# Row gathers of the first expert tiles, the two stores of a tile, and the place of the router product in a fused GNN and mixture-of-experts kernel

## The diff under test

The two buffers of the low weight halves (`stage_l`), free by then, serve as row buffers three and four for tiles 0 to 3; there are four token buffers and four semaphores to match. VectorE copies the token numbers of tiles 0 to 3 at the start of the last row tile. GpSimd issues the gathers of tiles 0 to 3 ahead of the next to last scatters, and those of tiles 4 and 5 right behind these, ahead of the first store. A tile's two stores wait together for the stores of the tiles before, and no longer the second for the first. The router product stands behind the first half of the low pass.

```diff
--- before.py
+++ after.py
@@ -126,7 +126,7 @@
         stage = sb("stage", [P, 2, CH])
         stage_h = sb("stage_h", [P, 2, CH], F16)
         stage_l = sb("stage_l", [P, 2, CH], F16)
-        xg = [stage_h[:, b, :].rearrange("p (s d) -> p s d", s=SUB) for b in range(2)]
+        xg = [a[:, b, :].rearrange("p (s d) -> p s d", s=SUB) for a in (stage_h, stage_l) for b in range(2)]
         y_out = [stage[:, b, 0:SUB * D].rearrange("p (s d) -> p s d", s=SUB) for b in range(2)]
         y32 = [stage[:, b, SUB * D:2 * SUB * D].rearrange("p (s d) -> p s d", s=SUB) for b in range(2)]
         b2 = sb("b2", [P, E, D])
@@ -205,7 +205,7 @@
         tile_row = sb("tile_row", [1, TILES], I32)
         listed = sb("listed", [P, TILES, SUB, 2], I32)
         mark = sb("mark", [P, HE])
-        tok = [sb(f"tok{b}", [P, SUB], I32) for b in range(2)]
+        tok = [sb(f"tok{b}", [P, SUB], I32) for b in range(4)]
         dest = [sb(f"dest{b}", [P, SUB], I32) for b in range(2)]
         gate = [sb(f"gate{b}", [P, SUB]) for b in range(2)]
 
@@ -237,7 +237,7 @@
         w_in = [sem(f"w_in{b}") for b in range(2)]
         table_put = sem("table_put")
         listed_in = [sem(f"listed_in{b}") for b in range(2)]
-        xg_in = [sem(f"xg_in{b}") for b in range(2)]
+        xg_in = [sem(f"xg_in{b}") for b in range(4)]
         y_put = sem("y_put")
         consts = sem("consts")
         pads_ready = sem("pads_ready")
@@ -319,6 +319,11 @@
                 return stage_h[:, v, :], stage_l[:, v, :]
             return tuple(W_mats[:, 2 * (c // NCH) + half, h, v * CH:(v + 1) * CH] for h in range(2))
 
+        def row_buffer(m, b):
+
+            j = 2 * m + b
+            return j if isinstance(j, int) and j < 4 else b
+
         def chunks_of(t):
 
             return [t] if t < 4 else [4, 5] if t == 4 else [t + 1] if t < NT - 1 else []
@@ -487,28 +492,31 @@
 
             def gather(m, b):
 
-                j = 2 * m + b
-                waits_apart(pool, (tok_ready, j + 1), (xt_ready, j - 1))
-                if isinstance(j, int) and j < 2:
+                j, k = 2 * m + b, row_buffer(m, b)
+                if isinstance(j, int) and j < 4:
+                    pool.wait_ge(tok_ready, j + 1)
                     pool.wait_ge(rows_out, 32 * 2 * EQ)
                     pool.wait_ge(wsplit_out[b], 32 * (E - HE) * NCH // 2)
+                elif isinstance(j, int) and j < 6:
+                    waits_apart(pool, (tok_ready, j + 1), (xt_ready, j - 3))
+                else:
+                    waits_apart(pool, (tok_ready, j + 1), (xt_ready, j - 1))
                 if isinstance(j, int) and j == EARLY:
                     pool.wait_ge(rows_out, 32 * NPAIR)
                     pool.wait_ge(pads_out, 16 * 2 * SUB)
                 early = isinstance(j, int) and j < EARLY
                 for s in range(SUB):
-                    pool.indirect_dma_start(xg[b][:, s, :], None, xn_rows[0:EQ * 4 * P, :] if early else xn_rows,
-                                            bass.IndirectOffsetOnAxis(tok[b][:, s:s + 1], 0)
-                                            ).then_inc(xg_in[b], 16)
+                    pool.indirect_dma_start(xg[k][:, s, :], None, xn_rows[0:EQ * 4 * P, :] if early else xn_rows,
+                                            bass.IndirectOffsetOnAxis(tok[k][:, s:s + 1], 0)
+                                            ).then_inc(xg_in[k], 16)
 
             def put(m, b):
 
                 j = 2 * m + b
-                waits_apart(pool, (y_ready, j + 1))
+                waits_apart(pool, (y_ready, j + 1), (y_put, 16 * SUB * j))
                 for s in range(SUB):
                     if isinstance(m, int) and m == LAST:
                         pool.wait_ge(y_ready, j + 1 + s)
-                    waits_apart(pool, (y_put, 16 * (SUB * j + s)))
                     pool.indirect_dma_start(out, bass.IndirectOffsetOnAxis(dest[b][:, s:s + 1], 0),
                                             y_out[b][:, s, :], None, compute_op=ALU.add
                                             ).then_inc(y_put, 16)
@@ -521,13 +529,13 @@
 
             gather(0, 0)
             gather(0, 1)
-            scatter(EQ)
             gather(1, 0)
             gather(1, 1)
+            scatter(EQ)
+            gather(2, 0)
+            gather(2, 1)
             put(0, 0)
-            gather(2, 0)
             scatter(EQ + 1)
-            gather(2, 1)
             put(0, 1)
             step(3)
             with pool.Fori(4, LAST) as m:
@@ -979,9 +987,10 @@
             def tokens(m, b):
 
                 j = 2 * m + b
+                j, k = 2 * m + b, row_buffer(m, b)
                 wait(dve, listed_in[b], 16 * (m + 1))
-                wait(dve, xg_in[b], 16 * SUB * m)
-                dve.tensor_copy(tok[b][:, :], listed[:, bass.ds(j, 1), :, 0].rearrange("p a s -> p (a s)")
+                wait(dve, xg_in[k], 0 if isinstance(j, int) and j < 4 else 16 * SUB * (m - 1))
+                dve.tensor_copy(tok[k][:, :], listed[:, bass.ds(j, 1), :, 0].rearrange("p a s -> p (a s)")
                                 ).then_inc(tok_ready, 1)
 
             def h_parts(m, b):
@@ -1049,6 +1058,9 @@
                 counts(t)
                 if t > 0:
                     make_low(t, 1)
+                if t == NT - 1:
+                    for j in range(4):
+                        tokens(j // 2, j % 2)
                 if t % 2 and t >= 3:
                     rows_low((t - 3) // 2)
                 if t % 4 == 2 and t >= 6:
@@ -1074,27 +1086,22 @@
                     weight_low(c)
                 if t == NT - 3:
                     early_tiles()
-                if t == NT - 1:
-                    tokens(0, 0)
-                    tokens(0, 1)
             residual(NT - 1)
             variances(NPAIR - 1)
             list_places(NQ - 2)
-            tokens(1, 0)
             norm_rows(NPAIR - 1)
+            tokens(2, 0)
             h_parts(0, 0)
-            tokens(1, 1)
+            tokens(2, 1)
             rows_low(NPAIR - 1)
             less_max(NQ - 1)
             h_parts(0, 1)
             first_choice(NQ - 1)
             outputs(0, 0)
             second_choice(NQ - 1)
-            tokens(2, 0)
             h_parts(1, 0)
             list_places(NQ - 1)
             late_tiles()
-            tokens(2, 1)
             outputs(0, 1)
             h_parts(1, 1)
             outputs(1, 0)
@@ -1231,11 +1238,11 @@
                 high_pass(q, r, 0)
                 spread_scales(q, r)
                 high_pass(q, r, 1)
+                low_pass(q, r, 0)
                 if r == 1 and not first:
                     router(2 * q - 1, 1, q - 1)
                 if r == 3:
                     router(2 * q, 0, q)
-                low_pass(q, r, 0)
                 low_pass(q, r, 1)
 
             def body(q):
@@ -1277,7 +1284,8 @@
 
             def x_turn(m, b):
                 j = 2 * m + b
-                wait(pe, xg_in[b], 16 * SUB * (m + 1))
+                k = row_buffer(m, b)
+                wait(pe, xg_in[k], 16 * SUB * (1 if isinstance(j, int) and j < 4 else m))
                 early = isinstance(j, int) and j < EARLY
                 bank = early_xT if early else xT[b]
                 wait(pe, xs_ready, j if early else j - 1)
@@ -1286,7 +1294,7 @@
                         for c in range(DC):
                             at = h * DC * TT + c * TT + s * P
                             ins = pe.transpose(bank[:, at:at + P],
-                                               xg[b][:, s, h * D + c * P:h * D + (c + 1) * P], ident16[:, :])
+                                               xg[k][:, s, h * D + c * P:h * D + (c + 1) * P], ident16[:, :])
                 ins.then_inc(xt_ready, 1)
 
             def second(m, b, banks=None):
```

## What the kernel has to compute

```python
def gnn(cur, inc0):                       # N = 4096 nodes, D = 256
    head = (inc0 > 0).astype(f32)
    head = head / max(sqrt(sum(head * head, -1)), 1e-12)
    inc = inc0 + head
    return (inc @ cur) / sum(inc, -1)

def ffn(x):                               # E = 8 experts, K = 2, DFF = 1024
    probs = softmax(x @ router_w.T)
    w, idx = top_k(probs, 2)
    w = w / (sum(w, -1) + 1e-9)
    h = relu(einsum('lc,efc->lef', x, w1) + b1)
    y = einsum('lef,ecf->lec', h, w2) + b2
    return sum(take(y, idx) * w, 1)

x = x + gnn(layernorm(x), adj)
return x + ffn(layernorm(x))
```

## The kernel as it stood

| | before |
|---|---|
| median of 3 runs | 1012.77 us (1011.01 to 1013.6) |
| the profiled execution | 1013.56 us, span 1011.8 us |
| TensorE matmul busy | 921.8 us (91%) |
| VectorE / ScalarE / GpSimd busy | 738.5 / 626.0 / 305.9 us |
| TensorE busy in 100 to 480 us | 369.0 of 380 us |
| TensorE busy in 520 to 640 us | 94.5 of 120 us |
| TensorE busy in 700 to 980 us | 280.0 of 280 us |
| VectorE and ScalarE busy in 100 to 480 us | 351.6 and 338.3 of 380 us |

### Profiler output for the unedited kernel

How to read it: one execution, slowest core, us unless ns; L and a number is a source line. 1 busy time by engine, 2 the same in 40 slices (tenths; PEclk the granted TensorE clock), 3 DMA queues, 4 the chain that set the end, 5 groups by cost and what they waited for, 6 DMA issues and landing times.

```text
span 1011.8 us, 25076 instructions
## 1 busy us (share of the span) xinstructions
PE 921.8 (91%) x8452; PEld 814.0 (80%) x8453; DVE 738.5 (73%) x1526; ACT 626.0 (62%) x834; POOL 305.9 (30%) x239
## 2 busy tenths in 40 slices
PE   0789999999999999999996797999999999999993
PEld 0478888888888888888885686898889899888883
DVE  5889989899998999989994563555555565665561
ACT  4799888898888998888953332333443443443340
POOL 1000002205031040401305264545545445445532
PEclk9899999999999999999997898999999999999997
DMA  9636647777768877678619732323223233233222
GB/s 340 214 133 209 229 158 241 196 260 214 243 223 213 277 193 259 198 249 278 170 43 366 210 38 39 54 42 52 47 46 52 47 47 49 49 47 46 53 38 26
DMA packets 63452, 148.93 MB, mean 147 GB/s; under 512 B 13872, under 2 KB 40752, under 8 KB 53552
## 3 DMA queue, kind: packets, MB, share of 16 engines
q1 hardware_dynamic: 46304, 127.54, 39.6%
q0 software_dynamic: 17104, 20.85, 13.0%
HBM read 116.25 MB, written 32.11 MB: 147 GB/s over the span
## 4 chain that ended last, share of the span: by engine, by line
PE 73%; issue 8%; DMA 6%; ACT 5%; POOL 3%; DVE 3%; SPq 0%; POOLq 0%; ACTq 0%; DVEq 0%
PE PS L1136 9%; PE PS L1155 9%; PE PS L1166 9%; PE PS L1148 7%; PE PS L1306 6%; PE PS L1307 6%; PE PS L1308 6%; PE PS L1273 6%; PE PS L1274 6%; PE PS L1275 6%; DMA out<-stage,dest 2%; POOL table L478 2%; PE PS L1288 2%; DMA stage_h<-xn_rows,tok 1%; PE PS L1194 1%
## 5 line engine op out<-in xcount | busy, mean ns | idle before, releaser
L686 ACT ACTIVATE R<-PS,b 128x256 f32<-128x256 f32 x312 | 131.0, 471 | 260.5 <-PE PS L1275 260.5
L512 POOL DMA_INDIRECT out<-stage,dest x78 | 132.6, 1700 | 207.0 <-DMA out<-stage,dest 114.1
L478 POOL DMA_INDIRECT table<-entry,slots x64 | 91.5, 1430 | 277.2 <-DVE slots L912 259.8
L1273 PE MATMUL PS<-R,W 128*128 128x256 f16 x624 | 170.8, 274 | 3.4 <-DMA W<-w_split 2.2
L1306 PE MATMUL PS<-W,R 128*128 x624 | 171.6, 275 | 0.7 <-issue 0.7
L1307 PE MATMUL PS<-W,R 128*128 x624 | 171.5, 275 | 0.0
L1308 PE MATMUL PS<-W,R 128*128 x624 | 171.4, 275 | 0.0
L1274 PE MATMUL PS<-R,W 128*128 128x256 f16 x624 | 170.7, 274 | 0.0
L1275 PE MATMUL PS<-R,W 128*128 128x256 f16 x624 | 170.7, 274 | 0.0
L788 DVE SCALAR_TENSOR_TENSOR W<-W 128x2048 f16<-128x2048 f32 x64 | 146.0, 2285 | 5.5 <-ACT W L580 5.2
L569 ACT ACTIVATE W<-W 128x2048 bf16<-128x2048 f32 x64 | 121.7, 1902 | 11.6 <-DMA W<-adj_u 11.6
(11 more groups left out here) (155 smaller groups left out, 1326.8 us busy)
## 6 DMA issues: line engine op xcount, KB each, us to landing
W<-adj_u SPq DMA_DIRECT2D x64, 1024.0 KB, 7.9
stage<-w_all SPq DMA_DIRECT2D x32, 512.0 KB, 5.0
W<-w_split SPq DMA_DIRECT2D x12, 1024.0 KB, 11.3
w_split<-stage_h SPq DMA_DIRECT2D x24, 256.0 KB, 3.2
w_split<-stage_l SPq DMA_DIRECT2D x24, 256.0 KB, 3.5
W<-x SPq DMA_DIRECT2D x4, 1024.0 KB, 10.5
x1t<-x SPq DMA_DIRECT2D x16, 256.0 KB, 3.0
xn_rows<-xnt_hl SPq DMA_DIRECT2D x16, 256.0 KB, 7.5
```

The source lines that it names most:

```text
L512: pool.indirect_dma_start(out, bass.IndirectOffsetOnAxis(dest[b][:, s:s + 1], 0), y_out[b][:, s, :], None, compute_op=ALU.add).then_inc(y_ ...
L1273: pe.matmul(o, w1h, x_high, start=(c == 0), stop=False)
```

## Forecast, written ahead of the run

TensorE, never idle from 640 us until the tail, could gain in three places only: router 9 us, hand-over 14 us plus 1 us for clock, tail 4.5 us; sum 28.5 us, shaded to 25, giving 988 us, range 978 to 1001.

## On the chip

The edit saved 4.0% of the run time.

The changed kernel takes 972.14 us (median of 4 runs, 971.38 to 973.38) against 1013.04 us of the kernel before on the same chip: ratio 0.9598, 95% interval 0.9578 to 0.9618.

What follows compares the result with a forecast made beforehand.

Steps and rivals of the forecast that it cites:

- router term: Adjacency stage: 9 us off TensorE's 12.8 us of waits in 14 router products, as VectorE and ScalarE are over 90% busy.
- hand-over: Stretch at 520 to 640 us: gathers' 19.2 us of TensorE waits mostly go; 14 us gained, plus 1 us for clock.
- shading: Over the whole kernel: the summed gain of 28.5 us lowered to 25 us for overlap between the terms.
- tail: Last stores: without the wait between a tile's two stores, the last issue comes near 1000.5 to 1001 us, 4.5 us gained.
- the slower clock: Hand-over: 1 us gained for the granted clock that falls after each idle stretch of TensorE.
- the lists: Hand-over: early token copies make VectorE stand some 2.7 us for list loads, and the correction pass starts that much later.
- The way to a slower kernel: Adjacency stage and hand-over: copies hold VectorE perhaps 8 us, seventh tile's gather waits, router gain lost; about 1016 us; slower 0.03.

## Afterwards

### Why the gain was larger than forecast

The cause of the gain: TensorE is what bounds this kernel, and all three parts take away stretches in which it stood, and slow passes behind them, 42.2 us between the two profiled spans. The largest is the router product. The 42.2 us are 17.2 us more than the 25 us forecast: 9.2 us lie in the router term, 3.3 us in the hand-over, 3.5 us in the shading and 1.2 us in the tail and the stretch ahead of it. With the router product moved alone the kernel goes from 1014.1 to 996.8 us; the buffers and the order of the gathers alone give 1004.0 us, and the unchained stores alone 1000.6 us.

- **Router, forecast 9 us, measured 18.2 us.** That half a low pass, put ahead of the router product, covers its wait was right. The failed step was the discount from the 12.8 us of recorded waits to 9 us because VectorE and ScalarE were over 90% busy. It can be worked out: VectorE's 351.6 us in 380 us are about 28.4 us in every two row tiles, which took 30.62 or 30.82 us and take 29.46 or 29.66 us now. The new pace is still longer than VectorE's work, so nothing is lost to it; between 100 and 480 us TensorE went from 369.0 to 380.0 us busy of 380 us. The second error was to take the recorded waits (12.8 us in 14) as the whole price. A place costs 1.16 us where the row says 0.9 us, and once the clock fell behind such a wait, for 1.7 us.
- **Hand-over, forecast 15 us, measured 18.3 us.** The forecast was 14 us of waits and 1 us for the slower clock behind them. The clock was the term that it had too small. TensorE in this stretch, before and after (window, its length, busy us of PE, PEld, DVE, ACT and POOL, then granted clock, DMA share and GB/s):

```profile
517.71:657.01 139.30, 113.82 (x1012) 97.94 (x1009) 77.20 (x205) 42.94 (x93) 58.58 (x49) 0.91 0.52 134
499.56:620.53 120.97, 108.11 (x1011) 95.09 (x1009) 78.26 (x208) 43.69 (x93) 60.61 (x50) 0.97 0.60 155
```

TensorE stood 25.5 us before and 12.9 us after, 12.6 us less, and was busy 5.7 us less for the same matmuls, at a granted clock of 0.97 instead of 0.91: the slower passes cost 5.7 us more before than after, where the forecast had 1 us. Of the waits, those for the rows fell by 17.2 us (19.2 to 2.0), and the one for VectorE grew by 4.0 us, where the forecast had 2.7 us for the lists. VectorE did stand 2.9 us for them; the copies' own time (0.7 us) and TensorE's arriving 0.5 us earlier (with the router alone that wait is 2.73 instead of 2.27 us) make up the rest. In the traces the parts alone changed this stretch by -10.1 us (gathers), -6.9 us (stores) and +1.1 us (router), 15.9 us less together, so some 2.4 us come only with the parts together.

- **What frees the seventh tile was named wrongly.** The forecast gave all gather waits but 2 us to the two further row buffers and the order of the gathers, and counted the unchained stores in the tail only. With buffers and order alone the seventh tile's wait grew from 5.7 to 7.9 us; with the stores alone it fell to 0.8 us. GpSimd works its list off in order, and with the stores still chained it stood 8.4, 4.8 and 2.6 us between the two stores of the first three tiles, with the last scatters and the seventh tile's gather behind. The stores' part is 6.9 us in the hand-over and 5.0 us in the tail.
- **Tail, forecast 4.5 us, measured 5.35 us.** Right in mechanism: 4.1 and 4.5 us between two stores of a tile became 1.85 us twice.
- **The shading from 28.5 to 25 us had no row behind it.** It took 3.5 us off for overlap between the parts. The three parts alone measure 17.3, 10.1 and 13.5 us, 40.9 us together, and the whole gains 40.9 us. That the two are equal is partly chance: the parts are compared with 1014.1 us and the whole with 1013.0 us, and each part has an interval of about 4 us either way. An overlap of some microseconds stays possible, but nothing measured points to one.
- **The way to a slower kernel** (copies that hold VectorE until the lists land, waits that move to the seventh tile, a router gain lost to VectorE; then about 1016 us) happened in its first step alone, at 3 us instead of 8. With the copies of tiles 2 and 3 put back behind VectorE's work, the wait at the correction pass fell from 6.2 to 3.8 us.

The Trainium skill, in "TensorE: Matmul & The Clock Gate", section "HAM oscillation — how this bites in real kernels", describes a kernel in which TensorE's waits for DMA between short bursts of matmuls bring it back to the half clock each time. The trace agrees for the 6.25 us wait of the kernel after: the granted clock was 0.50 in 518 to 522 us, and the correction pass took 5.49 us, against 3.66 us at full clock. It also shows the fall behind shorter waits: behind the 2.27 us of the kernel before, the same pass took 5.33 us, with a granted clock of 0.64 and 0.51 in 532 to 536 us.

Stores of different tiles still wait for each other. The Trainium skill, in "DMA: Bandwidth & Descriptors", section "Rules for kernel authors", asks that an accumulating DMA wait for the earlier one where both touch the same bytes. The two stores of a tile carry tokens of one expert, each listed once, and the tile's padding entries have rows of their own, so they touch different rows; no run here tried stores of two tiles at once.

### What to carry to other kernels

Before discounting a gain because another engine is "over 90% busy", turn its busy time into microseconds per period and compare it with the new period. A short wait that recurs on the bounding engine costs more than its row: compare the distance between starts of the work around it with the same work unbroken, and look at the granted clock behind it. On an engine that issues DMAs in order, a wait between two of them is paid by everything queued behind, so read the price of a chain at each place where the queue is late, not at the end of the kernel alone.

### What the runs showed of the hardware

- An indirect accumulating store issued while the expert weights stream in took 10.1 us until the next one could be issued (566.95 to 577.02 us, in the kernel with the new buffers and gather order and the stores still chained); the DMA share was 1.03 and 386 GB/s were moved meanwhile. In the quiet tail it is 3.8 us (983.82 to 987.65 us in the same kernel), at a DMA share of 0.27 and 34 GB/s. Two such stores issued 1.9 us apart in the tail released the next tile's 4.5 us after the second was issued (957.35 to 961.82 us), against 4.5 us for a single one before (1001.07 to 1005.53 us): in the tail the pair costs no more than the later of the two.
- Behind a wait of 1.18 us, with TensorE busy before it (4.00 of 4 us), the granted clock averaged 0.80 and 0.78 over two steps of 4 us, that is, part of them passed at 1.2 instead of 2.4 GHz. This came in two of the three kernels with 14 such waits, at the same wait (the kernel before, and the one with the gathers alone, whose low pass at 127.77 us took 5.35 us too), and not in the one with the stores alone, where the same wait is 1.17 us and the pass behind it took 3.68 us. In the three kernels without these waits the granted clock was 1.00 from 56 to 512 us. What decides between the two cases was not measured.
